# A two-layer cross-attention kernel on eight cores: another order of work in the first layer, a second probability buffer, and other banks for the second layer's values

### What does this kernel compute?

```python
# layer 0
h, kv = rmsnorm(x) , rmsnorm(ctx)
q, k = rope(h @ Wq), rope(kv @ Wk);  v = kv @ Wv
probs = softmax(q @ k.T / 8 + mask)                 # per head, 128 x 77
x = x + (probs @ v) @ Wo
n = rmsnorm(x)
x = x + (silu(n @ Wgate) * (n @ Wup)) @ Wdown
# layer 1
q, k, v, r = x @ Wq, ctx @ Wk, ctx @ Wv, positions @ Wr
scores = ((q + cb) @ k.T + rel_shift((q + pb) @ r.T) + segment_term) / 8 - 1e30 * mask
attn = (softmax(scores) @ v) @ Wo
f = layernorm(attn + x)
out = layernorm(relu(f @ W1 + b1) @ W2 + b2 + f)
```

### What was edited?

In layer 0 TensorE's step starts with the transposed queries and scores of entry t+1, goes on with the projections of t+2, and only then takes the probabilities of entry t, whose scores were made in the step before. The probabilities of layer 0 alternate between two buffers, and its values between three. Their transposes go to banks 6, 7, 0 and 1, the weighed values to banks 6 and 7, most second-layer queries to banks 0 and 1. VectorE rotates the queries of t+2 in step t and gates entry t-1 there. In layer 1 the weighed values go to banks 3 and 4, the second half of the scores comes between the two halves of the weighed values, and the second exponentials come before the relu. Waits are adapted, and a scratch area for DMA descriptors is set to 1024.

```diff
-Q1_BANKS = {B - 3: (0, 1), B - 2: (6, 7), B - 1: (4, 3)}
+Q1_BANKS = {B - 2: (6, 7), B - 1: (4, 3)}
+PT_BANKS = (6, 7, 0, 1)
 
 KB = 4
 KEY_STEPS = {0: 0, 1: 1, LAG + 2: 2, LAG + 4: 3}
 KEY_PIECES = CC // 2
+
+AV_BANKS = (3, 4)
...
+        P0 = [P, sb("P_odd", [128, NH, C])]
...
             def transpose_q(f, k):
                 pe.wait_ge(a["q_roped"], f + 1)
-                at_least(pe, a["pt_out"], 4 * f)
+                at_least(pe, a["at_out"], 2 * (f - 1))
                 for c in range(4 * k, 4 * k + 4):
                     mm = nc.tensor.transpose(ps[:, 6 + k, (c % 4) * S:(c % 4 + 1) * S],
                                              QA[:, 2 * c:2 * c + 2, :].rearrange("q u d -> q (u d)"), ident[:, :])
@@ -417,7 +421,9 @@
                 pe.wait_ge(a["kt_out"], f + 1)
                 pe.wait_ge(a["qt_out"], 2 * (f + 1))
                 if k == 0:
-                    at_least(pe, a["at_out"], 2 * f)
+                    at_least(pe, a["pt_out"], 4 * (f - 1))
+                    reach("key_out", g["key_out"], issued["key"])
+                    reach("q_out", e["q_out"], issued["q"])
                 for i in range(4):
                     mm = nc.tensor.matmul(ps[:, S_BANKS[2 * k + i // 2], (i % 2) * 2 * C:(i % 2 + 1) * 2 * C], QT0[:, 4 * k + i, :],
                                           KT0[:, k, :, :].rearrange("p u c -> p (u c)"), start=True, stop=True)
@@ -428,15 +434,18 @@
                     if n % 2 == 0:
                         pe.wait_ge(s["p_normed"], 2 * m + n // 2 + 1)
                     if n == 0 and s is a:
-                        pe.wait_ge(a["q_out"], 2 * upto_last(m + 2))
+                        pe.wait_ge(a["s_masked"], 2 * upto_last(m + 2))
+                    if n == 2 and s is a:
+                        pe.wait_ge(a["q_out"], 2 * upto_last(m + 3))
+                    banks, probs = (PT_BANKS, P0[m % 2]) if s is a else (S_BANKS, P)
                     for slot in range(4 * n, 4 * n + 4):
-                        mm = nc.tensor.transpose(ps[0:C, S_BANKS[n], (slot % 4) * S:(slot % 4 + 1) * S], P[:, slot, :], ident[:, :])
+                        mm = nc.tensor.transpose(ps[0:C, banks[n], (slot % 4) * S:(slot % 4 + 1) * S], probs[:, slot, :], ident[:, :])
                     mm.then_inc(s["pt_ready"], 1)
 
             def weigh_values0(m, p, k):
                 pe.wait_ge(a["pt_out"], 4 * m + 2 + 2 * k)
                 for u in range(2):
-                    mm = nc.tensor.matmul(ps[half(u), k, :], VA0[p][:, 2 * k + u, :], PT[:, 8 * k + u:8 * k + 8:2, :],
+                    mm = nc.tensor.matmul(ps[half(u), 6 + k, :], VA0[m % 3][:, 2 * k + u, :], PT[:, 8 * k + u:8 * k + 8:2, :],
...
+                banks = Q1_BANKS.get(b, (0, 1))
                 if banks == (0, 1):
+                    pe.wait_ge(a["pt_out"], 4 * upto_last(step + 1))
+                    reach("q_out", e["q_out"], issued["q"])
+                    issued["q"] = 2 * (b + 1)
+                elif banks == (6, 7):
                     pe.wait_ge(a["at_out"], 2 * B)
-                elif banks == (6, 7):
-                    pe.wait_ge(a["pt_out"], 4 * B)
...
-                elif k == 0:
-                    pe.wait_ge(e["pt_out"], 4 * (f - 1) + 2)
                 else:
-                    pe.wait_ge(e["at_out"], 2 * f)
+                    pe.wait_ge(e["pt_out"], 4 * (f - 1) + 2 + 2 * k)
...
             def weigh_values1(m, p, k):
                 pe.wait_ge(e["v_out"], 2 * (m + 1))
-                pe.wait_ge(e["pt_out"], 4 * m + 3 + k)
+                pe.wait_ge(e["pt_out"], 4 * m + 2 + 2 * k)
+                if k == 0:
+                    at_least(pe, e["ht_out"], m - 1)
+                    pe.wait_ge(a["x1t_out"], B)
+                else:
+                    at_least(pe, e["y_ready"], m)
+                pieces_out()
                 for i in range(4):
                     for u in range(2):
-                        mm = nc.tensor.matmul(ps[half(u), 6 + k, i * S:(i + 1) * S], VA1[p][:, 2 * (4 * k + i) + u, :],
+                        mm = nc.tensor.matmul(ps[half(u), AV_BANKS[k], i * S:(i + 1) * S], VA1[p][:, 2 * (4 * k + i) + u, :],
...
             def step0(t):
                 p = t % 2
                 tiles = BD_STEPS.get(t, ()) if t < LAG else ()
-                if active(t):
-                    transpose_probs(t, a, range(4))
-                    weigh_values0(t, p, 0)
-                    weigh_values0(t, p, 1)
                 if t == -1:
                     project_relative((0, 1, 2))
                 if active(t + 1):
                     transpose_q(t + 1, 0)
                     transpose_q(t + 1, 1)
                     transpose_k(t + 1)
-                if t == 2:
-                    layer_out(t)
-                    pieces_out()
-                    position_biases((2,), 4)
-                if t in KEY_STEPS and t < LAG:
-                    layer_out(t)
-                    pieces_out()
-                    project_keys(KEY_STEPS[t], (0, 1), (4, 5))
-                if t in (LAG - 2, LAG - 1):
+                    scores0(t + 1, 0)
+                    scores0(t + 1, 1)
+                if active(t + 2):
+                    project(t + 2, p)
+                    project_kv(t + 2)
+                if active(t - 2) and t < LAG:
                     down0(t - 2, p)
-                if active(t - 3) and t < LAG:
-                    project_q1(t - 3, t)
-                if active(t + 1):
-                    scores0(t + 1, 0)
-                    if t in KEY_STEPS:
-                        project_keys(KEY_STEPS[t], (2, 3), (4, 5))
-                    if t == 2:
-                        position_biases((3,), 4)
-                    scores0(t + 1, 1)
-                for n in tiles:
-                    if n == 0:
-                        pe.wait_ge(a["kt_out"], t + 2)
-                    positions(n, t, BD_BANKS[n % 2], 2)
                 if active(t - 1):
                     transpose_normed0(t - 1)
-                if active(t - 2) and t < LAG - 2:
-                    down0(t - 2, p)
-                if t == LAG - 1:
-                    project_q1(t - 2, t)
-                if t == -1:
-                    project_kv(t + 2)
-                if active(t + 2):
-                    project(t + 2, p)
+                if active(t):
+                    transpose_probs(t, a, range(4))
+                if tiles:
+                    pe.wait_ge(a["kt_out"], t + 2)
+                    reach("x1t_out", a["x1t_out"], t - 1)
+                    reach("hnt_out", a["hnt_out"], t)
+                for n in tiles:
+                    positions(n, t, BD_BANKS[n % 2], 2)
                 if active(t - 1):
                     pieces_out()
                     gate_and_up(t - 1)
-                if active(t + 2) and t != -1:
-                    project_kv(t + 2)
+                if active(t):
+                    weigh_values0(t, p, 0)
+                    weigh_values0(t, p, 1)
+                if t in KEY_STEPS and t < LAG:
+                    project_keys(KEY_STEPS[t], (0, 1), (0, 1))
+                if active(t - 2) and t < LAG:
+                    project_q1(t - 2, t)
                 if t == 0:
                     pieces_out()
                     position_biases((0,), 3)
                 if active(t):
                     project_out0(t)
+                if t in KEY_STEPS and t < LAG:
+                    project_keys(KEY_STEPS[t], (2, 3), (0, 1))
                 if t == -1:
                     project_relative((3,))
                     pe.wait_ge(a["kv_out"], t + 3)
@@ -669,6 +672,11 @@
                 if t == 0:
                     pieces_out()
                     position_biases((1,), 3)
+                if t in (1, 2):
+                    pieces_out()
+                    reach("xp_ready", a["xp_ready"], t + 1)
+                    reach("ht_ready", a["ht_ready"], t)
+                    position_biases((t + 1,), 4)
...
                 if active(s):
                     weigh_values1(s, p, 0)
+                if active(s + 1):
+                    scores1(s + 1, 1)
+                if active(s):
+                    weigh_values1(s, p, 1)
+                if tiles:
+                    pe.wait_ge(e["at_out"], 2 * (s + 1))
                 for n in tiles[2:3]:
                     positions(n, s + LAG, (4, 3))
-                if active(s):
-                    weigh_values1(s, p, 1)
                 if active(s - 1) and s < B:
                     transpose_normed1(s - 1)
                 for n in tiles[3:4]:
                     positions(n, s + LAG, (4, 3))
                 if active(s + 1):
                     values(s + 1, 0)
-                for n in tiles[4:5]:
-                    positions(n, s + LAG, (4, 3))
-                if active(s + 1):
-                    scores1(s + 1, 1)
-                for n in tiles[5:6]:
+                for n in tiles[4:6]:
                     positions(n, s + LAG, (4, 3))
                 if active(s + 1):
```

(184 more changed lines are left out.)

15 lines of the change are left out of this document (2 added, 13 removed).

### Where does the old version spend its time?

One profiled execution on the slowest core, in us unless ns is written; L12 is line 12 of the kernel. 1 busy time (PEld: TensorE's weight loads), 2 busy tenths in 40 slices (PEclk: granted clock), 3 DMA queues, 4 the chain that ended last, 5 costly groups with the idle time before them and its releaser, 6 DMA issues.

```text
span 347.2 us, 6056 instructions; the slowest of 8 cores (344.3 to 347.2 us)
## 1 busy us (share of the span) xinstructions
PE 295.6 (85%) x2048; PEld 256.9 (74%) x2048; DVE 242.0 (70%) x440; ACT 213.4 (61%) x594; POOL 131.0 (38%) x115
## 2 busy tenths in 40 slices
PE   0886988989898989859788997999998989898873
PEld 0675766858596969559685997888898879797863
DVE  3797397686888888876614878573765784868654
ACT  3488797887858585921624135654778577674841
POOL 0627044271818182830006306051242644445031
PEclk9987698999999999969899898999999999999998
DMA  7996010101026100000635300222450303000000
GB/s 160 279 309 153 0 32 2 32 0 32 3 84 166 46 1 9 0 8 28 268 133 185 100 3 0 102 102 116 192 202 2 107 3 110 0 9 9 3 8 25
DMA packets 14934, 26.23 MB, mean 76 GB/s; under 512 B 5507, under 2 KB 10680, under 8 KB 14776
## 3 DMA queue, kind: packets, MB, share of 16 engines
q1 hardware_dynamic: 14904, 25.84, 23.3%
HBM read 16.54 MB, written 9.29 MB: 74 GB/s over the span
## 4 chain that ended last, share of the span: by engine, by line
PE 57%; DVE 18%; ACT 14%; issue 7%; DMA 1%; SPq 1%; POOL 1%; DVEq 0%; POOLq 0%; ACTq 0%
PE ps L545 9%; ACT P L821 8%; PE ps L513 6%; PE ps L422 5%; PE ps L465 5%; PE ps L568 4%; PE ps L496 4%; PE ps L433 4%; DVE RS L1071 3%; PE ps L355 3%; DVE P L1075 2%; PE ps L476 2%; PE ps L85 2%; DVE QB L1083 2%; DVE T L1095 2%
## 5 line engine op out<-in xcount | busy, mean ns | idle before, releaser
L821 ACT ACTIVATE P<-P,MX 128x77 f32<-128x77 f32 x256 | 67.5, 355 | 0.7 <-DVE MX L1201 0.7
L433 PE MATMUL ps<-ident,P 128*77 128x128 f32 x256 | 35.9, 286 | 15.4 <-DVE P L1075 15.2
L773 ACT COPY PT<-ps 77x512 f32<-77x512 f32 x64 | 34.0, 587 | 18.4 <-PE ps L433 18.4
L433 PEld LDWEIGHTS ps<-ident,P 128*77 128x77 f32 x256 | 29.3, 152 | 19.4 <-DVE P L1075 18.8
L1438 POOL TENSOR_TENSOR T<-segf,DS 128x1232 f32<-128x1232 f32 x8 | 18.1, 2266 | 60.8 <-DVE QT L1211 60.8
L1071 DVE TENSOR_REDUCE RS<-P 128x8 f32<-128x616 f32 x32 | 25.3, 791 | 20.1 <-ACT P L821 20.0
L1075 DVE TENSOR_TENSOR P<-P,RS 128x616 f32<-128x616 f32 x32 | 30.7, 958 | 1.1
L782 ACT COPY AT<-ps 128x512 f32<-128x512 f32 x32 | 18.7, 588 | 19.5 <-PE ps L568 13.2
L1197 DVE TENSOR_TENSOR P<-ps,T 128x616 f32<-128x616 f32 x16 | 12.7, 796 | 23.8 <-PE ps L545 23.8
L1448 POOL TENSOR_TENSOR rs<-ve,halfneg 128x1 f32<-128x1 f32 x16 | 13.9, 881 | 33.4 <-DVE ve L1237 33.4
L1379 POOL TENSOR_TENSOR T<-QE,rope_q 128x1024 f32<-128x1024 f32 x7 | 19.2, 2742 | 11.2 <-ACT QE L830 11.2
(11 more groups left out here) (157 smaller groups left out, 758.1 us busy)
## 6 DMA issues: line engine op xcount, KB each, us to landing
bd_scratch<-ev SPq DMA_DIRECT2D x32, 216.0 KB, 2.6
BD<-bd_scratch SPq DMA_DIRECT2D x8, 848.5 KB, 5.7
w_scratch<-BD SPq DMA_DIRECT2D x1, 1648.0 KB, 7.3
wo<-in_wo_dram SPq DMA_DIRECT2D x2, 512.0 KB, 7.5
WM<-w_scratch SPq DMA_DIRECT2D x1, 616.0 KB, 5.6
P<-in_wq_dram SPq DMA_DIRECT2D x2, 256.0 KB, 4.8
XT<-in_xT_dram SPq DMA_DIRECT2D x8, 64.0 KB
XC<-in_x_dram SPq DMA_DIRECT2D x8, 64.0 KB
```

What stands on the lines that cost most here:

```text
L433: mm = nc.tensor.transpose(ps[0:C, S_BANKS[n], (slot % 4) * S:(slot % 4 + 1) * S], P[:, slot, :], ident[:, :])
L773: nc.scalar.copy(PT[:, 4 * n:4 * n + 4, :], ps[0:C, S_BANKS[n], :].rearrange("c (n q) -> c n q", n=4)).then_inc(s["pt_out"], 1)
L821: last = nc.scalar.activation(P[:, n, :], P[:, n, :], ACT.Exp, bias=MX[:, n:n + 1])
```

### What were the times without the change?

| what | value |
| --- | --- |
| median of three runs | 349.18 us |
| profiled execution: its own time, span of its slowest core | 349.07 us, 347.2 us |
| TensorE matmul, weight load | 295.6 us (85%), 256.9 us (74%) |
| VectorE, ScalarE, GpSimd | 242.0 us (70%), 213.4 us (61%), 131.0 us (38%) |
| chain that ended last | PE 57%, DVE 18%, ACT 14%, issue 7% |
| first layer: gate-and-up matmuls (L465) on the chain start at | 84.52, 102.20, 119.90, 137.60 us (17.7 us apart) |
| second layer: relu (L912) on the chain starts at | 263.84, 278.50, 295.24, 309.90, 324.34 us (14.7 us apart, 16.7 with key pieces) |
| eight exponentials (L821), chain | 2.0 us |
| sum (L1071), product (L1075) of eight heads, mean | 791 ns, 958 ns |
| mask or score addition of eight heads (L1062, L1197), mean | 796 ns |

### What happened to the run time?

New time over old: 1.181, so slower.

The changed kernel takes 412.22 us (411.36 to 412.74, four runs) beside 348.89 us for the kernel before on the same chip: a ratio of 1.181, 95% interval 1.177 to 1.184. The profiled execution took 412.09 us.

A forecast was written before the change was run, and what follows sets the result against it. The prediction took TensorE to set the pace where the change acts, with VectorE then closer. Savings of 4 + 2 + 1 + 4 = 11 us off 349.2, of which 10 were taken, gave 339 us, range 331 to 347.

The forecast's parts named there:

- TensorE's three waits of the first layer: First-layer steady steps: waits for normalised probabilities, rotated queries and the gated product, 1.6 us per step, should go.
- VectorE stands closer: First-layer step: 15.4 us of VectorE work and nearly 2 us idle give about 17.0 us, not 16.1; six steps save 4.
- One microsecond gained in the opening, two in the step with position pieces: First layer: 1 us saved in the opening, 2 us in the position-piece step, whose queries come a step earlier.
- The second layer gains 4 us: Second layer: earlier second scores remove most of TensorE's 1.29 us wait, 1 us in some five clean steps, 4 us overall.
- The way to the other side: First layer: VectorE's fixed order holds TensorE, step 18.5 us; position step stretched too, kernel near 353 us; slower had chance 0.10.

The follow-up runs named there:

- the four edits: Changed kernel with output projection's wait narrowed, GpSimd's cosine part earlier, opening work of ScalarE and VectorE reordered, third and fourth position biases later: 390.44 us, ratio 1.117.

### Why was the prediction wrong?

The forecast was 339 us; the kernel took 412.22.

**The main cause.** The new fixed lists of the engines do not fit together. Items that are ready stand behind items that come late, on four engines, and in the first layer this closes a loop around one step (one batch entry per stage): output projection, transposed queries, scores, projection of the next queries, rotation on GpSimd and VectorE, eviction of second-layer queries, and back to the output projection. A steady step went from 17.7 to 24.1 us; TensorE idles in it (4.0 us in one place) and then does its 16.1 us of matmuls in 19.0 us at a granted clock of 0.85. The second layer's part put alone on the kernel before took 366.35 us, so it costs 17 us and the first layer, by difference, 46 us. The trace of the changed kernel agrees: its first output projection of the second layer starts 46 us late. Edits of a few items in the lists gave back 22 of the 46 us and 15 of the 17; for the other 24 us of the first layer the cause is in part open.

**The step that failed: TensorE's three waits of the first layer, 1.6 us a step, should go, and no new one was counted on TensorE.** The first half was right: in a steady step TensorE no longer waits for normalised probabilities, rotated queries or the gated product. The second half is what failed: a new wait of 4.0 us stands in front of the output projection. There TensorE waits, as it did before, for all open evictions of small pieces, those of the second-layer queries among them. Before, these queries used the output projection's bank 5. Now they use banks 0 and 1, so the wait protects nothing, but it was kept; and the queries are now projected right in front of it. Their eviction stands behind the rotation in VectorE's list, and the rotation's cosine part behind a root mean square in GpSimd's. With that wait narrowed the changed kernel took 405.1 us, with GpSimd's two items swapped 404.64, with both 405.35: the loop is broken (steady steps of 19.3 to 19.5 us), yet the two do not add up. In such a step VectorE is busy 17.3 of 19.5 us and waits 1.8 us for the queries; in the run with the wait alone narrowed it was busy 14.1 of 19.0 us and waited 3.2 us for GpSimd's cosine part and 1.8 us for the queries. Either way its list fills the step.

**VectorE stands closer: 15.4 us of work and nearly 2 us of idle time, put at 17.0 us a step.** The two figures add up to 17.4, not 17.0. The mechanism was right as a limit behind the loop, and the term for its work too small. With the loop gone the step is 19.4 us, VectorE busy 17.3 us of it; the idle time, 1.6 to 1.8 us, was as estimated. The estimate took its work as the 15.4 us of before and left out that its two-input products lengthen when they meet one of GpSimd's: the second sine product takes 2.85 us beside GpSimd's cosine product and 0.68 us alone. With this product left out of the kernel with the four edits, that step was 17.3 us and the kernel 377.65 us instead of 390.44. That total had been expected (374 to 380 us), and came in part by luck: of six steps only two lost over 2 us, 6.2 us came out of the step with position pieces, and the next product of VectorE collided in its place (1.91 us for 0.80).

**One microsecond gained in the opening, two in the step with position pieces.** The latter gained 6.4 us (39.3 to 32.9), but took 36.0 us once the loop was broken, so about half of that gain went again. That earlier queries made the rest of it was not tested. The opening lost 13.8 us: the first output projection starts at 61.0 us instead of 47.2. A part of it is again an item in front of a ready one: ScalarE waits 6.5 us for VectorE's relative positions before it evicts the first queries. In two more steps, in front of matmuls for the position biases, TensorE waited for a residual of VectorE's (3.2 and 4.0 us with the loop's two edits in). With these mended as well the kernel took 390.44 us instead of 405.35, and the first output projection started at 55.5 us. The other 8 us of the opening were not tried; in the new order entry 0's probabilities stand behind entry 1's queries and scores, and so behind entry 1's rotation, which is a likely cause and not a shown one.

**The second layer gains 4 us, as the weighed values leave the scores' banks.** It lost 17. The prediction put the price of the new banks at nothing. About 10 us are the banks: weighed values moved to banks 3 and 4 alone made 358.72 us, nearly all in and around the steps that put position or key pieces into bank 3, 4 or 5 (32.7 us for 25.4 in the step with position pieces, of which 4.1 are matmuls at a granted clock of 0.84 instead of 1.00), while clean steps, those without such pieces, stayed at 14.5. The remaining 8 us, and more, are one place in ScalarE's list. TensorE issues the second scores earlier as forecast, but this delays the second weighed values by 2 us, and their eviction stands ahead of the first exponentials, which wait 2.9 us after their maxima. With the exponentials put in front of that eviction the whole second-layer part took 351.69 us instead of 366.35 and a clean step 13.6 us, 1.1 us less than before: the gain of 1 us per step was there, and the list had hidden it. What is left of the loss, 3 us over the kernel before, is the price of the banks (31.7 us for 25.4 in the step with position pieces) less this gain. A first explanation, that VectorE's product colliding with GpSimd's (2.03 us for 0.80) set the 16 us, fell: without the collision the kernel took 367.28 us, as the relu came late instead.

**The way to the other side** that was named, VectorE's fixed order holding TensorE so that a step takes 18.5 us and the kernel 353, was one part of it and far too mild: 24.1 us and 412.

**What stays open.** Of the first layer's 46 us, four edits gave back 22 (412.22 to 390.44). Of the other 24, 8 are the rest of the opening, about 11 the five steps behind it and about 6 the longer passage between the layers (36.0 us after the four edits, 29.7 before); the opening's rest and the passage were not tried. For the steps, VectorE's list is shown to matter by leaving out one product, which shortens its work and the rotation at once, and not by finding a better order. Why the step with position pieces became 6.2 us shorter without that product is open too.

### What carries over to other kernels?

When work is moved on one engine of a pipeline with fixed lists, write down for every item of the other lists when its input will now be ready, and compare that with the item in front of it; a saved wait on the busiest engine is worth nothing if a neighbour's list still has the old order. When a buffer moves to another bank, go through every collective wait that covered the old one, and through everything that already lives in the new bank. VectorE, busy 86% of a step before the change (15.2 of 17.7 us), had no room for a wait in the middle of its list, nor for products that grow beside GpSimd's.

### What did the runs show of the hardware?

- A VectorE product with both inputs in SBUF does not share time with a GpSimd product that is already running; it ends as if it had started shortly before that one ended. L1424 on GpSimd ran from 339.53 to 341.80 us; VectorE's L1066 began at 340.42 and ended at 342.45, that is 0.65 us after it, where alone it takes 0.80. The one-input sum L1062, of which 0.62 us ran beside the same product, kept its 0.78 us, and so did one that ran wholly beside GpSimd's small products from 42.17 us on. The Trainium skill, "SBUF — State Buffer", section "Who interferes with whom", says that an instruction of VectorE with two SBUF inputs contends with a GpSimd one that reads SBUF, that the port pair which they share is an exclusive lock, so that the order of issue decides who waits, and that a reduction never contends on this chip; by that rule, the trace agrees.
- Waits of TensorE can cost twice in this kernel. Behind the 4.0 us wait the output projection's matmuls took 3.75 us for 1.95, at a granted clock of 0.50, the lower of the two levels (1.2 GHz). In the run in which VectorE handed over the segment term later, eight matmuls behind a wait of 1.23 us, with one of 0.74 us shortly before it, took 2.02 us at a granted clock of 0.51. In the step before, the same eight took 1.13 us behind a wait of 1.15 us, so not every such wait brings the clock down. Over the whole kernel the same 2048 matmuls are 317.0 us of busy time for 295.6.
